# Group attention with normalisation behind the value product, and two orders of work changed in latent attention

### Which function is being tuned?

```python
# group attention: 32 query heads of 16 features, 8 key heads
scores = jnp.einsum('bkgld,bksd->bkgls', q, k) * scale
scores = scores + encoder_attention_mask[:, :, None, :, :]
attn = jax.nn.softmax(scores, axis=-1)
out = jnp.einsum('bkgls,bksd->bkgld', attn, v)
...
# latent attention: 16 heads of 32 features, 256 keys (128 of the context, 128 of the rows)
attn = jnp.einsum('bkhd,bnhd->bhkn', q, kmat) / DH
attn = jnp.where(full_mask[:, None, None, :], attn, -jnp.inf)
attn = jax.nn.softmax(attn.astype(jnp.float32), axis=-1).astype(q.dtype)
attn_out = jnp.einsum('bhkn,bnhd->bkhd', attn, v).reshape(b, k_len, H)
```

### What was edited?

In group attention the exponentials are no longer multiplied by the inverse sums. The sums of a sequence's 32 heads are written in the order of the output's features; VectorE inverts them in one instruction, GpSimd spreads the 32 inverses over 512 features, TensorE transposes the result in four blocks through an added use of the transposes' banks, VectorE copies it to SBUF, and the copy of the value product out of PSUM becomes a multiplication by it. The transposes of the exponentials wait for the exponentials.

In latent attention VectorE's row maxima of units 1 to 3 stand behind the masks of all four units (unit 0's behind the second mask), among the first copies; and the transposes of unit 0's second group stand ahead of the first queries.

```diff
@@ -977,17 +977,23 @@
 
             def latent_body(it):
                 mask_bias(it)
+
                 for u in range(U):
                     scale_and_mask(it, u)
                     if is_first(it) and u == 0:
                         dve.wait_ge(v_bias_loaded, 16)
                     values(it, u)
-                    row_max(it, u)
-                    if u >= UPS:
-                        invert(it, u - UPS)
+                    if u == 1:
+                        row_max(it, 0)
+                row_max(it, 1)
+                invert(it, 0)
+                row_max(it, 2)
                 if not is_first(it):
                     output(it - 1, 1)
-                copy_probs(it, 0)
+                copy_probs(it, 0, [0])
+                invert(it, 1)
+                row_max(it, 3)
+                copy_probs(it, 0, [1, 2, 3])
                 copy_probs(it, 1, [0, 1, 2])
                 invert(it, 2)
                 copy_probs(it, 1, [3])
@@ -1300,12 +1306,12 @@
                     outputs(it - 1, 1, 0)
                     outputs(it - 1, 1, 1)
                 transpose_probs(it, 0, 0)
+                transpose_probs(it, 0, 1)
                 if later:
                     queries(it + 1, 0, 0)
-                transpose_probs(it, 0, 1)
+                weigh_values(it, 0, 0)
                 if later:
                     queries(it + 1, 0, 1)
-                weigh_values(it, 0, 0)
                 transpose_probs(it, 0, 2)
                 if later:
                     queries(it + 1, 1, 0)
@@ -1389,6 +1395,10 @@
     def slots(b):
 
         return [4 * r + b for r in range(4)]
+
+    def sum_column(u, j):
+
+        return (2 * (u % 2) + j // 8) * 8 + 2 * (j % 4) + j // 4 % 2
 
     def is_last(it, k):
         return isinstance(it, int) and it == NIT - 1 and k == SL - 1
@@ -1417,16 +1427,19 @@
         msk = sb("mask", [128, SL, NK])
         S = sb("scores", [128, U, 16, 128])
         negmax = sb("negmax", [128, U, HU])
-        rowsum = sb("rowsum", [128, U, HU])
+        rowsum = sb("rowsum", [128, SL, NH])
+        rinv = rowsum
         PT = sb("probs_t", [128, 4, 4, 128])
+        ri = sb("ri", [128, D])
+        rinv_by_feature = sb("rinv_by_feature", [128, D])
         o_t = sb("o_t", [128, SL, C, T])
         sc = ps("sc", [128, 4, BANK])
 
 
         through_identity = [("t", 0, 0), ("t", 0, 1), ("t", 0, 2), ("t", 0, 3),
-                            ("t", 1, 0), ("t", 1, 1), ("t", 1, 2), ("t", 1, 3),
+                            ("t", 1, 0), ("t", 1, 1), ("t", 1, 2), ("t", 1, 3), ("ri", 0),
                             ("t", 2, 0), ("t", 2, 1), ("t", 2, 2), ("t", 2, 3),
-                            ("t", 3, 0), ("t", 3, 1), ("x", 0), ("x", 1), ("t", 3, 2), ("t", 3, 3)]
+                            ("t", 3, 0), ("t", 3, 1), ("x", 0), ("x", 1), ("t", 3, 2), ("t", 3, 3), ("ri", 1)]
         body_uses = [("PQ"[n % 2], item, 2 if item[0] == "x" else 0) for n, item in enumerate(through_identity)]
         body_uses += [("A", ("v", 0), 0), ("A", ("q", 0), 1), ("A", ("q", 1), 1), ("A", ("k", 0), 1),
                       ("A", ("k", 1), 1), ("A", ("out", 1), -1), ("A", ("out", 0), 0),
@@ -1452,8 +1465,7 @@
         max_done = sem("max_done")
         exp_done = sem("exp_done")
         rinv_done = sem("rinv_done")
-
-        probs_scaled = sem("probs_scaled")
+        rinv_spread = sem("rinv_spread")
         normed = sem("normed")
         scaled = sem("scaled")
         y_done = sem("y_done")
@@ -1548,35 +1560,30 @@
                 pool.wait_ge(xres_loaded[k], it * 16 + 16)
                 nc.gpsimd.tensor_tensor(xres[:, k, :], xres[:, k, :], row(cfg["bo"]), ALU.add).then_inc(xres_done, 1)
 
-            def scale_probs(it, u, groups=range(4)):
-
-                for r in groups:
-                    pool.wait_ge(rinv_done, (it * U + u) * 2 + r // 2 + 1)
-                    heads = S[:, u, :, :].rearrange("p (i r) t -> p i r t", r=4)[:, :, r, :]
-                    nc.gpsimd.tensor_tensor(heads, heads, bcast(rowsum[:, u, 4 * r:4 * r + 4], [128, 4, T], 2),
-                                            ALU.mult).then_inc(probs_scaled, 1)
+            def spread_inverse(it, k):
+                pool.wait_ge(rinv_done, it * 2 + k + 1)
+                if k == 1:
+                    pool.wait_ge(pj.full_sem(("ri", 0)), pj.uses_with(it, ("ri", 0)))
+                by_head = bcast(rinv[:, k, :], [128, NH, HD], 2)
+                nc.gpsimd.tensor_tensor(rinv_by_feature[:, :].rearrange("p (h d) -> p h d", h=NH),
+                                        by_head, bcast(const["ones"][:, 0:NH], [128, NH, HD], 2), ALU.mult)\
+                    .then_inc(rinv_spread, 1)
 
             def body(it):
-                scale_probs(it, 1)
                 if not is_first(it):
                     scale_output(it - 1, 0)
+                spread_inverse(it, 0)
                 residual_bias(it, 0)
-                scale_probs(it, 2)
-                scale_probs(it, 3)
                 if not has_later(it, 1):
                     first.scale(pool, following, minus_half)
                 if not is_first(it):
                     norm_scale(it - 1, 1)
-                if has_later(it, 1):
-                    scale_probs(it + 1, 0, [0, 1])
+                spread_inverse(it, 1)
                 if not is_first(it):
                     scale_output(it - 1, 1)
                 residual_bias(it, 1)
-                if has_later(it, 1):
-                    scale_probs(it + 1, 0, [2, 3])
                 norm_scale(it, 0)
 
-            scale_probs(0, 0)
             run_ahead(pool, body)
             scale_output(NIT - 1, 0)
             norm_scale(NIT - 1, 1)
@@ -1600,12 +1607,13 @@
                 last.then_inc(pj.free_sem(item), 1)
 
             def exponentials(it, u, part):
-                wait_count(act, probs_scaled, ((it - 1) * U + u) * 4 + 2 * part + 2)
+                if part == 0 and u % UPS == 0:
+                    wait_count(act, rinv_spread, it * 2 + u // UPS - 1)
                 act.wait_ge(max_done, (it * U + u) * PARTS + part + 1)
                 for j in range(part * HP, part * HP + HP):
                     at = 4 * (j % 4) + j // 4
                     nc.scalar.activation(S[:, u, at, :], S[:, u, at, :], ACT.Exp, bias=negmax[:, u, at:at + 1],
-                                         accum_out=rowsum[:, u, j:j + 1])\
+                                         accum_out=rowsum[:, u // UPS, sum_column(u, j):sum_column(u, j) + 1])\
                         .then_inc(exp_done, 1)
 
             def copy_probs(it, u, r):
@@ -1723,16 +1731,19 @@
                 nc.vector.tensor_copy(PT[:, r, :, :], pj.bank(item)[:, :].rearrange("p (i t) -> p i t", i=4))\
                     .then_inc(pj.free_sem(item), 1)
 
-            def invert(it, u, begin=0, end=PARTS):
-
-                dve.wait_ge(exp_done, (it * U + u) * HU + end * HP)
-                heads = slice(begin * HP, end * HP)
-                nc.vector.reciprocal(rowsum[:, u, heads], rowsum[:, u, heads]).then_inc(rinv_done, end - begin)
-
-            def gather(it, k):
+            def invert_sums(it, k):
+                dve.wait_ge(exp_done, it * U * HU + (k + 1) * UPS * HU)
+                nc.vector.reciprocal(rinv[:, k, :], rowsum[:, k, :]).then_inc(rinv_done, 1)
+
+            def copy_inverse(it, k):
+                dve.wait_ge(pj.full_sem(("ri", k)), pj.uses_with(it, ("ri", k)))
+                nc.vector.tensor_copy(ri[:, :], pj.bank(("ri", k))[:, :]).then_inc(pj.free_sem(("ri", k)), 1)
+
+            def normalise(it, k):
+                dve.wait_ge(pj.free_sem(("ri", k)), pj.uses_with(it, ("ri", k)))
                 dve.wait_ge(pj.full_sem(("pv", k)), pj.uses_with(it, ("pv", k)))
-                nc.vector.tensor_copy(o_t[:, k, :, :].rearrange("p c t -> p (c t)"), pj.bank(("pv", k))[:, :])\
-                    .then_inc(pj.free_sem(("pv", k)), 1)
+                nc.vector.tensor_tensor(o_t[:, k, :, :].rearrange("p c t -> p (c t)"), pj.bank(("pv", k))[:, :],
+                                        ri[:, :], ALU.mult).then_inc(pj.free_sem(("pv", k)), 1)
 
             def output(it, k):
                 dve.wait_ge(pj.full_sem(("out", k)), pj.uses_with(it, ("out", k)))
@@ -1747,14 +1758,13 @@
                 if is_first(it):
                     dve.wait_ge(v_bias_loaded, 16)
                 else:
-                    gather(it - 1, 1)
+                    normalise(it - 1, 1)
                 values(it, 0)
                 copy_probs(it, 0, 1)
                 values(it, 1)
                 if not is_first(it):
                     output_stats(it - 1, 0)
                 copy_probs(it, 0, 2)
-                invert(it, 1)
                 scale_and_mask(it, 2)
                 row_max(it, 2, 0)
                 row_max(it, 2, 1)
@@ -1762,22 +1772,22 @@
                     output_norm(it - 1, 0)
 
                 copy_probs(it, 1, 0)
+                invert_sums(it, 0)
                 copy_probs(it, 1, 1)
```

(26 more changed lines are left out.)

### What did one profiled run look like?

The page is one execution under the profiler, slowest core; times in us unless marked ns, Lnnn a source line. Parts: engine busy times, 40 slices in busy tenths (PEclk is TensorE's granted clock), DMA queues, the critical chain, the costliest instruction groups (busy, mean ns, idle before and its releaser), DMA issues. The chain is left out here.

```text
span 3251.7 us, 58799 instructions
## 1 busy us (share of the span) xinstructions
PE 3020.7 (93%) x21184; PEld 2197.2 (68%) x21184; DVE 2049.7 (63%) x3098; ACT 1243.0 (38%) x4419; POOL 1259.9 (39%) x899
## 2 busy tenths in 40 slices
PE   7999799989999889987899999997799999899999
PEld 5666566669999756655676677675455545499998
DVE  4665455564544468885899999998254454564543
ACT  2444344442322357762343443442243333332322
POOL 3555355551000045663566666666033223330000
PEclk9999899999999899998999999998899999999999
DMA  4111141110000231111111111111130011011010
GB/s 166 54 42 34 53 159 55 49 40 27 13 26 26 75 146 55 55 42 63 47 41 43 49 53 36 42 50 30 66 144 28 33 34 37 33 41 39 19 39 14
DMA packets 104318, 170.31 MB, mean 52 GB/s; under 512 B 16512, under 2 KB 54016, under 8 KB 100736
## 3 DMA queue, kind: packets, MB, share of 16 engines
q1 hardware_dynamic: 99296, 124.58, 12.0%
q10 hardware_dynamic: 4896, 44.04, 3.4%
HBM read 135.03 MB, written 33.55 MB: 52 GB/s over the span
## 5 line engine op out<-in xcount | busy, mean ns | idle before, releaser
L2818 POOL TENSOR_TENSOR rec_S<-rec_S,rec_r_t 128x1024 f32<-128x1024 f32 x128 | 306.1, 2392 | 255.9 <-DVE rec_S L3149 254.6
L3149 DVE TENSOR_TENSOR_SCAN rec_S<-rec_decay,rec_S 128x1024 f32<-128x1024 f32 x128 | 303.6, 2373 | 8.9 <-DVE rec_S L3134 2.1
L581 POOL TENSOR_TENSOR latent_scores<-latent_scores,region_a 128x1024 f32<-128x1024 f32 x64 | 119.9, 1895 | 390.8 <-DVE region_a L881 390.1
L1607 ACT ACTIVATE group_scores<-group_scores,group_negmax 128x128 f32<-128x128 f32 x512 | 197.6, 391 | 33.7 <-DVE group_negmax L1716 23.9
L1556 POOL TENSOR_TENSOR group_scores<-group_scores,group_rowsum 128x512 f32<-128x512 f32 x128 | 130.6, 1050 | 176.9 <-DVE group_rowsum L1730 176.9
L671 ACT ACTIVATE latent_scores<-latent_scores,region_a 128x256 f32<-128x256 f32 x256 | 126.4, 498 | 67.7 <-DVE region_a L858 67.7
L671 ACT ACTIVATE cross_scores<-cross_scores,cross_negmax 128x128 f32<-128x128 f32 x256 | 98.8, 390 | 78.0 <-DVE cross_negmax L858 77.9
L671 ACT ACTIVATE self_scores<-self_scores,self_negmax 128x128 f32<-128x128 f32 x256 | 98.7, 389 | 78.0 <-DVE self_negmax L858 77.9
L2216 ACT ACTIVATE mlp_h_t<-mlp_h_t,vectors 128x128 f32<-128x128 f32 x256 | 81.3, 390 | 114.5 <-DVE mlp_h_t L2311 92.1
L2216 ACT ACTIVATE pmlp_h_t<-pmlp_h_t,vectors 128x128 f32<-128x128 f32 x256 | 81.3, 390 | 113.5 <-DVE pmlp_h_t L2311 91.1
L3454 PE MATMUL rec_rec_out<-rec_S,head_sum 128*32 128x256 f32 x1024 | 84.1, 401 | 43.1 <-POOL rec_S L2818 42.0
(11 more groups left out here) (475 smaller groups left out, 7942.7 us busy)
## 6 DMA issues: line engine op xcount, KB each, us to landing
rec_vb<-v_by_head SPq DMA_DIRECT2D x32, 512.0 KB, 4.3
region_a<-in_C_w ACTq DMA_DIRECT2D x2, 4096.0 KB, 20.0
region_a<-in_G_w ACTq DMA_DIRECT2D x2, 4096.0 KB, 19.1
self_xres<-in_x SPq DMA_DIRECT2D x16, 256.0 KB, 2.7
cross_ctx_t<-in_ctx_t SPq DMA_DIRECT2D x16, 256.0 KB, 3.4
cross_xres<-rows_A SPq DMA_DIRECT2D x16, 256.0 KB, 2.6
mlp_x<-rows_B SPq DMA_DIRECT2D x16, 256.0 KB, 2.8
group_ctx_t<-in_ctx_t SPq DMA_DIRECT2D x16, 256.0 KB, 3.2
```

The source lines that it names most:

```text
L581: nc.gpsimd.tensor_tensor(heads, heads, inverse, ALU.mult).then_inc(probs_scaled, 1)
L1607: nc.scalar.activation(S[:, u, at, :], S[:, u, at, :], ACT.Exp, bias=negmax[:, u, at:at + 1], accum_out=rowsum[:, u, j:j + 1])\
L2818: nc.gpsimd.tensor_tensor(S[u % 4][:, :, :], S[u % 4][:, :, :], bcast(r_t[:, s.k, UNITS[u][0], :], [128, JH, T], 1), ALU.mult)\
L3149: nc.vector.tensor_tensor_scan(St[:, :, :].rearrange(flat), decay[m][:, :, :].rearrange(flat), St[:, :, :].rearrange(flat), 0.0, ALU.mult, ...
```

### What were the times without the change?

| | |
|---|---|
| median of 3 runs | 3253.26 us (3252.29 to 3256.7) |
| profiled execution | 3253.45 us, its span 3251.7 us |
| TensorE matmul, busy share of the span | 93% |
| VectorE, ScalarE, GpSimd | 63%, 38%, 39% |
| exponentials of group attention (L1607, ScalarE) | 512 x 391 ns |
| scaling by the inverse sums, group (L1556, GpSimd) | 128 x 1050 ns |
| scaling by the inverse sums, latent (L581, GpSimd) | 64 x 1895 ns |
| stretch 1200 to 1300 us (group): TensorE, VectorE busy | 92.68 us, 80.60 us |
| stretch 2500 to 2600 us (latent): TensorE, VectorE busy | 97.55 us, 41.24 us |

### Did it help?

The kernel now needs 0.62% more time.

| | before | after |
|---|---|---|
| median | 3253.28 us (6 runs, 3252.06 to 3256.7) | 3274.45 us (6 runs, 3270.45 to 3277.67) |
| profiled execution, its span | 3253.45, 3251.7 us | 3270.45, 3268.7 us |

The ratio is 1.0062 (95% interval 1.005 to 1.0073): 20 us slower.

What follows compares the result with a forecast made beforehand. The prediction took TensorE to bound both stretches. Group attention's 12 + 4 - 10 - 1 = 5 us less and latent attention's 2 us less gave 3246 us, range 3235 to 3257 us.

Steps and rivals of the forecast that it cites:

- 5 us less in group attention: Group attention: 12 us of waits behind GpSimd's scaling plus 4 us, less 10 us of added transposes and 1 us of VectorE.
- 2 us less in latent attention: Latent attention, eight iterations: a 0.27 us wait per unit largely goes, against transposes waiting for GpSimd; 2 us less.
- The named reason, a wait for GpSimd: Latent attention: unit 0's inverse comes later, so its transposes wait for GpSimd; counted within the 2 us less.
- The prediction's slower case: Waits turn to ScalarE's exponentials, added transposes cost 10 us, latent transposes wait 1 us an iteration: 3262 us; slower by over 0.2%: 0.13.
- TensorE's wait ahead of the scores: Latent attention: masks spaced 5.16 us apart against TensorE's 4.85 us a unit; the 0.27 us wait largely goes.
- cover: Latent attention: unit 0's transposes, moved ahead of the queries, lose the queries' cover for their wait for GpSimd.
- 15 us forecast net of VectorE's added work: Group attention: 12 us from waits behind the scaling and 4 us ahead of value products, less VectorE's 1 us.
- TensorE's wait ahead of the phase's first transposes of probabilities: Group attention's start: of 7.97 us behind GpSimd's scaling some 3 us go, since four exponentials must still end.
- Its wait of 6.43 us in the second iteration: Group attention: TensorE's second wait behind GpSimd's scaling, ahead of the probabilities' transposes, should go whole.
- Ahead of the value products: Group attention: TensorE's 13.2 us wait, partly behind VectorE's copies, may shrink; 4 us counted over the phase.
- The added transposes: Group attention: 64 added transposes, each occupying 0.16 us of TensorE, cost 10 us.
- VectorE's work: Group attention: 24 inverses fewer (5.4 us), 16 copies more (11 us); 5.6 us more, of which 1 us may reach TensorE.

### Why was the prediction wrong?

The prediction was 3246 us, 7 us faster: 5 us less in group attention, 2 us less in latent attention. The kernel became 20 us slower. In the profiled executions group attention came out 13.3 us shorter and latent attention 28.6 us longer (551.0 us instead of 522.4).

**The step that failed: latent attention, "2 us less".** The prediction saw that the maxima between the masks spaced the scores, and that unit 0's inverse would come later. It followed unit 0 only. It didn't follow unit 1's maximum, which the change puts behind all four masks and values, to what waits for it: unit 1's eight exponentials, behind them in ScalarE's order the copies of the next rows out of the two PSUM banks, and so unit 0's first transposes, which need those banks. TensorE waits 2.2 us there in six iterations and 5.62 us in the first; its waits ahead of the transposes into the first of these banks rose from 1.5 to 22.0 us over the phase, 18.9 of them for ScalarE's copies. **This is the main cause of the loss:** with unit 1's maximum one unit earlier, and nothing else touched, latent attention fell from 551.0 to 526.3 us, and the kernel took 3251.36 us instead of 3274.45. With unit 1's maximum left late and only ScalarE's two copies put ahead of the exponentials, latent attention took 534.7 us and the kernel 3256.85 us.

**The named reason, a wait for GpSimd, was real, but hidden, and sized at too little.** With ScalarE's copies out of the way, the transposes waited for the scaling by the inverse: 4.34 us in the first iteration, 0.81 or 0.90 us in the next six, 12.3 us over the phase against 1.2 us before the change. So the 2 us counted as the net, with this wait in it, would have failed without the wait for ScalarE's copies as well. Unit 0's inverse stands right behind unit 1's maximum in VectorE's order, so both waits have the one root; with that maximum one unit earlier 3.4 us of waits for the scaling were left. The prediction's slower case, waits of 1 us an iteration and 3262 us, rested in part on this wait.

**The clock was not in the sum.** Behind some of the waits TensorE's granted clock fell from 2.4 to 1.2 GHz. Latent attention's matmuls took 510.16 us instead of 500.64: 9.5 of its 28.6 us. With twenty unused transposes put into the wait of each iteration, 18.8 us of added matmuls, the kernel took 3264.31 us, 10 us less than with the wait empty, and the matmuls that the kernel needs took 500.4 us. The Trainium skill, TensorE: Matmul & The Clock Gate, section "What's actually happening", says that the array's clock is gated to one of these two levels by how busy TensorE has been. This trace agrees: the first queries behind the wait took 3.45 us, and 1.89 us where the wait was filled.

**Ahead of the scores the gain had about the size counted, but most of the wait stayed.** The prediction said that TensorE's wait ahead of the scores largely goes. It fell from 8.0 to 5.8 us over the phase.

**The moved transposes lost no cover that can be seen.** With the maxima as before and only the transposes moved, latent attention took 523.5 us, against 523.4 with neither. Behind the wait that the late maxima bring, the move cost 6.3 us (551.0 us, against 544.7 with the late maxima alone).

**Group attention: right in direction, too small.** The forecast was 5 us less; with latent attention's orders left as they were, the change brought some 11 us (3243.24 us against 3254.67, ratio 0.9967, 0.9956 to 0.9979). The waits came out in their sum, 15 us forecast net of VectorE's added work against 16.1 us less idle time of TensorE, but the terms missed to either side, so the sum is luck in part. TensorE's wait ahead of the phase's first transposes of probabilities fell from 7.97 to 1.88 us, more than the 3 us counted. Its wait of 6.43 us in the second iteration didn't go whole: 4.43 us came back as a wait for ScalarE's copies. Ahead of the value products 4 us were counted, and the waits there fell from 24.0 to 22.2 us over the phase. The added transposes were rightly sized: 10 us forecast, 10.6 us measured. VectorE's wait for sums went from 7.0 us in 200 us to none, as said. VectorE's work was counted with 24 inverses less, 5.4 us, which are the figures of a 200 us stretch; over the phase 39 inverses (8.9 us) became 16 longer ones (5.5 us). Its busy time rose by 8.5 us (282.58 to 291.07), not by 5.6, but only 1 us of the sum hung on that. The missing term was again the clock: with 16.1 us less idle time the unchanged matmuls took 7.8 us less, at a granted clock of 0.97 instead of 0.94.

### What carries over to other kernels?

Before an instruction is moved back in an engine's order, follow everything that waits for it on the next engine, and there all that stands behind it: a copy that only frees a bank can be the one that matters. A wait on the engine that bounds the kernel can have two prices, its length and the matmuls behind it at the lower clock, and an idle stretch removed can pay both back.

### What did the runs show of the hardware?

The wait of 2.2 us ahead of unit 0's first transposes didn't always lower the clock. After the change it came in six iterations of the profiled execution, and the 10 us behind it show these granted clocks, as a share of 2.4 GHz (the number behind the count of matmuls; the first line is behind the 5.62 us wait of the first iteration):

```profile
2360.00:2370.00 10.00, 9.37 (x42) 0.73 0.01 2
2428.00:2438.00 10.00, 9.21 (x61) 1.00 0.16 58
2494.00:2504.00 10.00, 9.17 (x48) 0.83 0.14 52
2562.00:2572.00 10.00, 9.45 (x53) 0.83 0.14 52
2629.60:2639.60 10.00, 9.45 (x62) 1.00 0.17 52
2695.60:2705.60 10.00, 9.43 (x52) 0.83 0.16 52
2763.00:2773.00 10.00, 9.35 (x61) 1.00 0.17 55
```

Behind three of the six it fell, with the same work before and behind the wait; with the late maxima and the transposes in their old place it was two of six. Where the wait was 0.81 or 0.90 us, with ScalarE's copies moved ahead of unit 1's exponentials, it fell behind none of six. What decides between equal waits these runs don't show.
